# Expert results of a mixture-of-experts layer: accumulating scatters into one row a token, in place of plain scatters into two

## What was changed

`ytab` gets one row a token and 1,024 spare rows. The scatters add to what a row holds, and the scatters of one expert wait until those of the expert before have landed. A slot without a token goes to a spare row of its own, where before its index was out of bounds and left out. `y` is loaded once a token, the second summand and an addition on VectorE are gone, and `ye` has four buffers in place of two.

```diff
-        ytab = nc.dram_tensor("ytab", [2 * N, D], f32).ap()
+        ytab = nc.dram_tensor("ytab", [N + SPARE, D], f32).ap()
...
-        ye = sb("ye", [128, 2, 3, D])
+        ye = sb("ye", [128, AHEAD, 3, D])
...
-                eng.dma_start(tiles(y)[r2][rp], tiled(ytab[:, :])[r2][rp]).then_inc(s_yl[rp], 16)
+                eng.dma_start(tiles(y[:, 0:NT, :])[r2][rp], tiled(ytab[0:N, :])[r2][rp]).then_inc(s_yl[rp], 16)
...
             def scatter(j, k):
                 this = pool.compute_val(j + 1 + START)
+                added = pool.compute_val(24 * (j + k % 2) + ZEROED)
                 pool.wait_ge(s_sct[0], ZEROED)
                 pool.wait_ge(s_dst, this)
+                pool.wait_ge(s_sct[1 - k % 2], added)
                 pool.wait_ge(s_y1, this)
...
                     g_.indirect_dma_start(
                         out=ytab[:, :], out_offset=bass.IndirectOffsetOnAxis(ap=dst[0:rows, k, m:m + 1], axis=0),
-                        in_=ye[0:rows, k % 2, m, :], in_offset=None,
-                        bounds_check=last_result, oob_is_err=False).then_inc(s_sct[k % 2], 16)
+                        in_=ye[0:rows, k, m, :], in_offset=None,
+                        compute_op=ALU.add).then_inc(s_sct[k % 2], 16)
...
             def weigh(j, k):
                 ac.wait_ge(s_ed, j + 1 + START)
-
-                ac.wait_ge(s_sct[k % 2], 24 * (j - k % 2) + ZEROED)
...
+                v.scalar_tensor_tensor(spare[:, k], tokf[:, bass.ds(3 * j, 3)], float(N), cst[:, C_SLOT:C_SLOT + 3],
+                                       ALU.is_equal, ALU.mult).then_inc(s_spare, 1)
...
-                v.scalar_tensor_tensor(dst[:, k], ne1[:, k], float(N), tok[:, bass.ds(3 * j, 3)],
-                                       ALU.mult, ALU.add).then_inc(s_dst, 1)
+                dv.wait_ge(s_spare, j + 1)
+                v.tensor_tensor(dst[:, k], spare[:, k], tokf[:, bass.ds(3 * j, 3)], ALU.add).then_inc(s_dst, 1)
...
-            q = group(B - 1, True)
-            dv.wait_ge(s_yl[1], 32)
-            v.tensor_tensor(y[:, q, :], y[:, q, :], y[:, NT + q.start:NT + q.stop:2, :], ALU.add).then_inc(s_y3, 1)
...
                 for i, t in enumerate(group_tiles(g, True)):
-                    for c in range(choices):
-                        last = t_.matmul(bank[SUM_BANK[g]][:, 128 * i:128 * i + 128], ident, y[:, c * NT + t, :],
-                                         start=False, stop=i == 3 and c == choices - 1)
+                    last = t_.matmul(bank[SUM_BANK[g]][:, 128 * i:128 * i + 128], ident, y[:, t, :],
+                                     start=False, stop=i == 3)
                 last.then_inc(s_sum, 1)
```

More of the change, by code:

```diff
@@ L40 @@
 ZEROED = 64
+SPARE = 1024
 AHEAD = 4
@@ L120, in build @@
         ones = sb("ones", [128, 2])
-        zeros = sb("zeros", [128, 512])
+        zeros = sb("zeros", [128, (N + SPARE) // 8])
         idle = sb("idle", [128, 512], bf16)
@@ L210, in build @@
         dst = sb("dst", [128, AHEAD, 3], i32)
+        spare = sb("spare", [128, AHEAD, 3])
         wdiff = sb("wdiff", [128, AHEAD, 3])
@@ L293, in build @@
         s_idx, s_dst = sem("index_copied"), sem("destinations_ready")
+        s_spare = sem("spare_rows_ready")
         s_gt, s_gtc = sem("gathered_transposed"), sem("gathered_T_copied")
@@ L298, in build @@
         s_yl = [sem("y_of_even_tiles_loaded"), sem("y_of_odd_tiles_loaded")]
-        s_y3 = sem("last_choices_added")
         s_sum = sem("result_summed")
@@ L421, in _ @@
             pool.wait_ge(s_zero, 1)
+            fill = (N + SPARE) // 8
             for k in range(8):
-                pool.dma_start(ytab[N // 4 * k:N // 4 * (k + 1), :].rearrange("(p r) d -> p (r d)", p=128),
+                pool.dma_start(ytab[fill * k:fill * (k + 1), :].rearrange("(p r) d -> p (r d)", p=128),
                                zeros[:, :]).then_inc(s_sct[k % 2], 16)
@@ L435, in _ @@
             n = in_use(pool)
-            last_token, last_result = pool.to_reg(N), pool.to_reg(2 * N - 1)
+            last_token = pool.to_reg(N)
             def gather(j, k):
@@ L582, in weigh @@
                 ac.wait_ge(s_ed, j + 1 + START)
-                ac.wait_ge(s_sct[k % 2], 24 * (j - k % 2) + ZEROED)
                 ac.wait_ge(s_dst, j + 1 + START)
                 for m, rows in enumerate(SLOT_ROWS):
-                    last = s_.activation(ye[0:rows, k % 2, m], bank[6][0:rows, 128 * m:128 * m + 128], ACT.Identity,
+                    last = s_.activation(ye[0:rows, k, m], bank[6][0:rows, 128 * m:128 * m + 128], ACT.Identity,
                                          scale=wslot[0:rows, k, m:m + 1])
@@ L964, in expert @@
                 dv.wait_ge(s_sct[k % 2], 24 * (j - k % 2) + 48 - 24 * AHEAD + ZEROED)
-                dv.wait_ge(s_tok, j + 1 + START)
-                v.scalar_tensor_tensor(dst[:, k], ne1[:, k], float(N), tok[:, bass.ds(3 * j, 3)],
-                                       ALU.mult, ALU.add).then_inc(s_dst, 1)
+                dv.wait_ge(s_spare, j + 1)
+                v.tensor_tensor(dst[:, k], spare[:, k], tokf[:, bass.ds(3 * j, 3)], ALU.add).then_inc(s_dst, 1)
                 for hb in range(HB):
@@ L1256, in _ @@
             for g in range(B):
[L1257 to L1261, removed]
+                pe.wait_ge(s_yl[g // 2], 32)
                 for i, t in enumerate(group_tiles(g, True)):
-                    for c in range(choices):
-                        last = t_.matmul(bank[SUM_BANK[g]][:, 128 * i:128 * i + 128], ident, y[:, c * NT + t, :],
-                                         start=False, stop=i == 3 and c == choices - 1)
+                    last = t_.matmul(bank[SUM_BANK[g]][:, 128 * i:128 * i + 128], ident, y[:, t, :],
+                                     start=False, stop=i == 3)
                 last.then_inc(s_sum, 1)
```

## What the kernel has to compute

```python
x = x + _layernorm(_L0_attn_ref(_layernorm(x)))
x = x + _layernorm(_L0_ffn_ref(_layernorm(x), ...))

def _L0_ffn_ref(x, gate_w, gate_b, ew1, ew3, ew2, sw1, sw3, sw2):
    logits = flat @ gate_w                              # 2048 tokens, 16 experts
    scores = _softmax(logits) + gate_b
    _, topi = jax.lax.top_k(scores, 2)                  # two experts a token
    weights = jnp.take_along_axis(logits, topi, axis=-1)
    capacity = 320
    def per_expert(gid, w1, w3, w2):
        ...                                             # the 320 tokens of largest weight
        y = _swiglu(flat[idx], w1, w3, w2) * jnp.where(valid, vals, 0.0)[:, None]
        return (idx, y)
    out = jnp.zeros_like(flat).at[idxs.reshape(-1)].add(ys.reshape(-1, Dx))
    return out + shared.mean(0)                         # two shared experts on every token
```

## Baseline

| | |
|---|---|
| median of three runs | 145.8 us |
| the profiled execution: time | 145.47 us |
| the profiled execution: span of the trace | 143.6 us |
| mean granted TensorE clock | 0.948 |
| TensorE matmuls, busy | 121.3 us (84%) |
| VectorE, busy | 95.4 us (66%) |
| GpSimd, busy | 62.9 us (44%) |
| chain that ended last: DMA y<-ytab | 8% of the span |
| chain that ended last: DMA ytab<-ye,dst | 3% of the span |

### Its profile

How to read it: one execution, slowest core, us unless ns; L and a number is a source line. 1 busy time by engine, 2 the same in 40 slices (tenths; PEclk the granted TensorE clock), 3 DMA queues, 4 the chain that set the end, 5 groups by cost and what they waited for, 6 DMA issues and landing times.

```text
span 143.6 us, 2949 instructions
## 1 busy us (share of the span) xinstructions
PE 121.3 (84%) x875; PEld 92.1 (64%) x875; DVE 95.4 (66%) x461; ACT 58.2 (41%) x160; POOL 62.9 (44%) x89
## 2 busy tenths in 40 slices
PE   6997999999999989978847899992998999999100
PEld 2346976777887667766525576671664999998100
DVE  0497699967999898988996277530413995029950
ACT  0367587663799333532433234504032100003660
POOL 7083246659941000000067775677773640007830
PEclk9999999999999999999999999999559999999855
DMA  3990000000783810000166415121111005990065
GB/s 99 234 338 17 0 0 0 7 0 0 284 302 75 204 27 5 0 5 2 40 198 178 121 47 157 26 47 46 46 48 34 12 0 146 222 219 1 0 146 146
DMA packets 16693, 12.49 MB, mean 87 GB/s; under 512 B 1644, under 2 KB 15598, under 8 KB 16674
## 3 DMA queue, kind: packets, MB, share of 16 engines
q1 hardware_dynamic: 11490, 6.89, 18.8%
q0 software_dynamic: 1600, 3.61, 8.4%
q10 hardware_dynamic: 3584, 1.77, 6.0%
HBM read 7.37 MB, written 5.05 MB: 86 GB/s over the span
## 4 chain that ended last, share of the span: by engine, by line
PE 47%; DVE 14%; DMA 14%; issue 8%; POOL 6%; ACT 5%; POOLq 1%; ACTq 1%; SPq 1%; DVEq 0%
DMA y<-ytab 8%; PE bank L1076 7%; PE bank L1081 7%; PE bank L1230 5%; PE bank L1009 4%; DMA ytab<-ye,dst 3%; PE bank L1219 3%; PE bank L1220 3%; DMA x_in<-in_L_attn_x 3%; PE bank L1036 3%; PE bank L1096 3%; PE bank L1051 3%; PE bank L1027 3%; POOL rstd L395 2%; DVE junk L923 2%
## 5 line engine op out<-in xcount | busy, mean ns | idle before, releaser
L455 POOL DMA_INDIRECT xg<-htab,tok x15 | 15.0, 999 | 35.1 <-DVE tok L930 31.0
L395 POOL TENSOR_TENSOR rstd<-var,half 128x4 f32<-128x4 f32 x16 | 17.0, 1062 | 28.8 <-DVE var L653 20.9
L560 ACT ACTIVATE gu<-bank 128x256 f32<-128x256 f32 x32 | 13.8, 442 | 19.9 <-PE bank L1081 19.9
L1076 PE MATMUL bank<-hT,w1s 128*128 128x256 f32 x64 | 20.3, 399 | 0.0
L1081 PE MATMUL bank<-hT,w3s 128*128 128x256 f32 x64 | 19.6, 387 | 0.0
L469 POOL DMA_INDIRECT ytab<-ye,dst x15 | 15.9, 1059 | 7.2 <-issue 3.7
L1009 PE MATMUL bank<-idle 128*128 128x512 bf16 x63 | 16.9, 420 | 1.2 <-DVE idle L659 1.2
L1230 PE MATMUL bank<-w2e,gue 128*128 128x128 f32 (+1 forms) x60 | 12.9, 335 | 2.8 <-DVE gue L971 2.8
L1118 PE MATMUL bank<-w2m,gu 128*128 128x128 f32 x128 | 14.5, 276 | 0.8 <-DVE gu L978 0.8
L1118 PEld LDWEIGHTS bank<-w2m,gu 128*128 128x128 f32 x128 | 14.4, 192 | 0.9 <-issue 0.9
L971 DVE TENSOR_TENSOR gue<-sile,bank 128x320 f32<-128x320 f32 x10 | 4.8, 487 | 15.3 <-ACT sile L579 15.1
(11 more groups left out here) (166 smaller groups left out, 219.8 us busy)
## 6 DMA issues: line engine op xcount, KB each, us to landing
ytab<-zeros POOLq DMA_DIRECT2D x8, 256.0 KB, 4.0
htab<-h SPq DMA_DIRECT2D x4, 264.0 KB, 5.1
y<-ytab ACTq DMA_DIRECT2D x2, 512.0 KB, 8.0
y<-ytab SPq DMA_DIRECT2D x2, 512.0 KB, 9.5
out<-x_in SPq DMA_DIRECT2D x7, 128.0 KB, 2.5
w1e<-in_L_ffn_ew SPq DMA_DIRECT2D x5, 128.0 KB, 2.1
w3e<-in_L_ffn_ew SPq DMA_DIRECT2D x5, 128.0 KB, 2.4
w2e<-in_L_ffn_ew SPq DMA_DIRECT2D x5, 128.0 KB, 2.4
```

The costliest lines, as they stand in the source:

```text
L395: g_.tensor_tensor(rstd[k][:, q], var[k][:, q], half[:], ALU.pow).then_inc(s_r[k], 1)
L455: g_.indirect_dma_start(out=xg[0:rows, k, m, :], out_offset=None, in_=htab[:, :], in_offset=bass.IndirectOffsetOnAxis(ap=rows_at[0:rows, m ...
L560: s_.activation(gu[:, at, half_], bank[UP_BANK[u]][:, 0:256], ACT.Silu)
L1076: t_.matmul(bank[UP_BANK[u]][:, 0:256], w1s[:, k // HB, 128 * (k % HB):128 * (k % HB) + 128], hT[:, at:at + 256], start=True, stop=True)
```

## On the chip

The edit cost 10.7% of the run time.

The changed kernel took 162.05 us (median of four runs, 160.82 to 162.48), the kernel before 146.38 us beside it: 1.107 times as long, with a 95% interval of 1.096 to 1.117. The prediction was 147.0 us, in a range of 143.3 to 152.0 us. Some executions in these comparisons ran slower at a lower granted clock on TensorE (the share of full speed that it was allowed), and the ratios given here leave them out.

The account below looks back on a forecast made before the run. The prediction took a serial chain of GpSimd scatters, last landing, y load, sums, norms and stores to bound the kernel; about 6.4 us lost to ordered adds against 5.2 won gave 147.0 us, range 143.3 to 152.0.

Parts of the forecast that it names:

- the wait for the expert before: Scatters on GpSimd: each expert's wait until the previous expert's have landed, 5.9 us an expert, about 6.4 us lost in all.
- ScalarE's stall: ScalarE's 5.34 us wait on a result buffer vanishes with four buffers; the last expert's result is ready some 5 us earlier.
- the four buffers' gain is not cashed: The last expert's result, ready some 5 us earlier, brings no gain because of the added wait between experts' scatters.
- the length of one expert in that chain: Ordered scatters: 5.9 us an expert, from first-to-third issue, a landing and a restart; the fifth lands near 123.4 us or later.
- 2.63 us from the first to the third issue: GpSimd's scatters of one expert: 2.63 us between first and third issue, read from the profile before (94.23 to 96.86 us).
- 3.0 us for a landing: An adding scatter's landing, estimated at 3.0 us from gathers that read device memory; plain scatters land in 2.2 us.
- the restart after a landing: GpSimd, between one expert's last landing and the next expert's first issue: about 0.3 us.
- 1.0 us set aside for issues slowed by VectorE's products: Last landing about 1 us later, since issues take 1.3 to 1.5 us beside VectorE's long multiplies.
- the way to a faster kernel that the prediction named: Adds land as fast as plain scatters, 2.2 us; the chain loses 4 us less, ending near 143.5 us.
- The load: Load of y, 1 MB instead of 2 MB: about 4.5 us less of the 11.28 us from issue to landing.
- the term for the matmuls: Half of the y matmuls behind the load go, some 0.5 to 1 us less.

## Afterwards

### Why the prediction was wrong

The kernel became 10.7% slower. The main cause: the adding scatters are dearer on GpSimd and stand one expert behind the other on the path that sets the end; from the first scatter's issue to the last landing the changed kernel took 41.6 us, the kernel before 23.8 us. With the order kept and plain writes in place of the adds that stretch took 28.9 us; with adds and no order (and two rows a token) it took 29.9 us; only both together gave 41.6. The halved load and what follows it gave back 3.5 us of the 17.8 us lost.

What was right: that the wait for the expert before turns the scatters into a chain; that this chain, and not ScalarE's stall, sets when y can be loaded; and that the four buffers' gain is not cashed. The reason given for the last, the ordered chain, was not needed: with four buffers and TensorE kept busy, plain scatters and no order, the kernel took as long as before (145.07 us, 1.011 times, interval 0.994 to 1.027), since GpSimd issued one scatter after the other without a gap.

The step that failed is the length of one expert in that chain. The prediction took 5.9 us: 2.63 us from the first to the third issue as with plain scatters, 3.0 us for a landing, 0.3 us to start again. It asked what an add costs in memory and not what it costs the engine that issues it, and it charged the restart after a landing with 0.3 us. In all its chain was 30.2 us, with 1.0 us set aside for issues slowed by VectorE's products; it was 41.6. The 11.4 us between come apart thus, but for 0.1 us of rounding:

| term | assumed | measured | over the chain |
|---|---|---|---|
| first to third issue of an expert | 2.63 us | 3.73 to 3.83 us | +5.6 us |
| one issue held beside VectorE's products | 1.0 us in all for the products | 5.75 us where others take 1.56 | +4.2, less the 1.0 us |
| from a landing to the next issue | 0.3 us | 0.82 us | +2.1 us |
| landing | 3.0 us | 2.86 to 3.72 us | +0.4 us |

- **Landing.** The 3.0 us came out, but by luck. The prediction took it from gathers, which read memory. An expert's last scatter landed 2.86 us after its start with adds and 2.11 with plain writes in the same order (the fifth expert); of these 0.75 us, 0.53 are the longer issue (1.43 against 0.90 us), and only 0.22 lie between the issue's end and the landing.
- **Issues.** Away from the products an adding issue kept GpSimd for 1.43 to 1.64 us where a plain one takes 0.9 to 1.0. With adds put into the kernel of two rows a token and four buffers, without any order, the kernel took 153.1 us, 1.045 times the kernel before. GpSimd's queue then carried 2,960 packets where the same scatters without adds made 1,600.
- **The hold.** The first adding scatter of the third expert began while VectorE multiplied the shared experts' halves, and ended 1.44 to 1.45 us after the last product in all three traces that keep this timing (products to 115.37, issue to 116.82 us in the changed kernel). With the products moved ahead of the experts that issue took 1.57 us, and the chain 37.5 us, though TensorE's down projections still ran beside it. So of the 17.8 us some 4.1 are this collision, which neither adds nor order alone showed: with adds but no order the longest issue took 2.1 us, with order but no adds 1.5 us.
- **Order.** With the order kept and the adds made plain writes (which loses a token's first result), the kernel took 149.5 us, 1.027 times the kernel before, with an expert every 5.6 us where nothing of the products fell in. Even adds as quick as plain writes would thus have lost to the kernel before. That was the way to a faster kernel that the prediction named, and put near 143.5 us (its own terms, 147.0 less 5 times 0.8 us, give 143.0): the writes landed in 2.1 us (2.7 beside the products), much as it supposes, but each restart took 0.82 us and not 0.3, and the 24 sums behind the load 5.50 us.
- **The load.** It was put at 4.5 us less, and 0.5 to 1 us less in matmuls. It went from 11.28 to 4.98 us on the chain, 6.3 less, since it goes by bytes. But TensorE, done at 121.4 us, stood idle for 20.6 us, its granted clock fell to 0.50 of full speed (of the levels 1.2 and 2.4 GHz the lower), and the 24 matmuls behind the load took 5.50 us; in the kernel before, at a granted clock of 1.00, the chain had 16 of them:

```profile
130.20 2.07 PE bank L1264 x16
```

So the term for the matmuls had the wrong sign: 3.4 us more on the chain, and not 0.5 to 1 us less. With 93 idle matmuls to bridge the gap the sums ran at full rate, which took 1.2 us off the stretch behind the last landing, but the time of the whole was not measurably another; after them GpSimd's four norms in a row set the end, where before the first groups were summed while the second half of y was still loading.

On the order itself, the Trainium skill's page "DMA: Bandwidth & Descriptors", section "Rules for kernel authors", says that nothing holds a row between an accumulating DMA's read and its write, so that another write in between is lost and the earlier DMA's semaphore must be waited for. No run here leaves the wait out on shared rows, so no run shows it.

### What to carry to other kernels

Before a transfer is moved into a mode that saves bytes, ask what the issuing engine pays for one issue, and whether the transfers may still overlap: here 1 MB less to load was worth 3.5 us with all that stands behind the load, and dearer issues in a chain of five experts cost 17.8. Where a load goes by bytes, narrower values save the same bytes with no order at all: a kernel with results in bfloat16, scattered plainly into two rows from four buffers, took 141.2 us, 0.976 times the kernel before (0.965 to 0.986), if the rounding may stand. And more buffers, which freed ScalarE of a stall of 5.34 us here, bring nothing while another engine on the path works without a gap.

### What the runs showed of the hardware

- An adding indirect scatter of 128 rows of 512 bytes takes GpSimd 1.56 to 1.63 us as a rule, a plain one 0.97 to 1.03 us, and the whole run moves 1,360 packets more on GpSimd's queue, with and without order (2,960 against 1,600, and 2,832 against 1,472). In the ordered chain the third scatter of an expert lands 0.75 us later, 2.86 against 2.11 us from its start, of which 0.53 us is the longer issue.
- VectorE's products of two operands slow most of GpSimd's issues beside them: plain ones to 1.34 to 1.50 us (some, of 0.98 to 1.06 us, were not slowed), adding ones to 1.7 to 2.1 us, and one adding issue ended only behind the last of the sixteen, in each of three traces (5.75, 6.17 and 6.27 us). The Trainium skill's page "SBUF — State Buffer", section "Who interferes with whom", says that a VectorE instruction with two inputs in SBUF contends with a GpSimd instruction that reads SBUF. The traces agree in the direction, if an indirect scatter's issue counts as one: no run shows what it reads, and the same section infers that such products leave descriptor generation alone, against which stand the lengthened issues here. Why one issue was held through sixteen instructions (9.7 us of them, of which it met the last 4.3) and others for half a microsecond or not at all stays open.
- The load of y, where the chain has the whole of it, took 11.2 to 11.6 us for 2 MB in pieces of 512 or 1,024 bytes and 4.9 to 5.5 us for 1 MB in pieces of 512 or 256 bytes.
